# Longer loop bodies, block-diagonal bands laid by transfers, and image-innermost data in a convolution, attention and MLP kernel

## The edit

In both convolutions the bands arrive block-diagonal: four transfers to a group, each to 32 partitions and in runs of 32 values, write into a buffer `band_raw` that POOL cleared once at the start of the stage. ACT copies it whole (768 columns) to the high part, DVE subtracts to get the low part, and the mask and POOL's products are gone. The stores move from SP's queue to ACT's. The data in `x_hi` and `x_lo` stand as column, row, image, so that the matmul reads 12 runs of 28; ACT and DVE read `x_raw` with a step of one image (288 bytes) between neighbours, and `finish` writes `res` with such a step. A loop body is 18 groups. The second convolution reads y itself, in pieces of 288 bytes, and `y_conv` is gone.

In the queries' stage all chunks are written out without a loop, x is loaded ahead of the weights, the transposes of the previous chunk come ahead of the convolved tokens on PE, and on ACT and DVE the pieces of the normalisation are put between the pieces of the outputs. In the attention the loop body is 10 heads, `turn` comes three steps later, the first 42 units use `ps_m` and both halves of `ps_s` in turn, and the clearing at the start is of the rows needed only, partly on POOL. The projection and the norm are written out without loops, and the projection's output buffer holds two chunks.

```diff
-def conv_stage(nc, tag, cmask, src, taps, affine, dst, nb=B):
-    LAST = PG // 3 - 1
+def conv_stage(nc, tag, src, taps, affine, dst, nb=B):
+    TURN = 18
+    FULL_TURNS = (PG - 3) // TURN
+    REST = 3 + FULL_TURNS * TURN
...
+        band_raw = sb("band_raw", [P, 3, 6, PC, PS])
-        x_hi = sb("x_hi", [P, 3, nb, RB + 2, WB + 2], F32R)
+        x_hi = sb("x_hi", [P, 3, WB + 2, RB + 2, nb], F32R)
...
-                at_least(sp, tap_lo_made, g - 2)
-                sp.dma_start(tap_raw[:, k], taps[g]).then_inc(tap_in[k], 16)
+                at_least(sp, band_lo_made, g - 2)
+                for c in range(PC):
+                    rows = slice(c * PS, (c + 1) * PS)
+                    sp.dma_start(band_raw[rows, k, :, c, :], taps[g, rows].rearrange("p (o s) -> p o s", s=PS)).then_inc(tap_in[k], 16)
...
+            def band(g, k):
+                act.wait_ge(tap_in[k], (uses(g, k) + 1) * PC * 16)
+                at_least(act, conv_done, g - 2)
+                act.activation(band_hi[:, k], band_raw[:, k], ACT.Copy).then_inc(band_hi_made, 1)
...
+            def store(g, k):
+                act.wait_ge(res_made, g + 1)
+                act.dma_start(dst_v[g], res[:, k].rearrange("p b r w -> p (b r w)")).then_inc(stored[k], 16)
             def body(g, k):
                 if within(g + 1):
-                    tap(g + 1, (k + 1) % 3)
+                    band(g + 1, (k + 1) % 3)
+                if not isinstance(g, int) or g >= 2:
+                    store(g - 2, (k + 1) % 3)
...
-                act.activation(x_hi[:, k, :, 1:RB + 1, 1:WB + 1], x_raw[:, k], ACT.Copy).then_inc(x_hi_made, 1)
+                act.activation(inner(x_hi, k), x_raw[:, k].rearrange("p b r w -> p w r b"), ACT.Copy).then_inc(x_hi_made, 1)
                 if not isinstance(g, int) or g >= 1:
                     finish(g - 1, (k + 2) % 3)
...
+            def band(g, k):
+                dve.wait_ge(band_hi_made, g + 1)
+                at_least(dve, conv_done, g - 2)
+                dve.tensor_tensor(band_lo[:, k], band_raw[:, k], f32(band_hi[:, k]), ALU.subtract).then_inc(band_lo_made, 1)
...
-                                             x[:, k, :, o:o + RB + 1, e:e + WB],
+                                             x[:, k, e:e + WB, o:o + RB + 1, :].rearrange("p w r b -> p w (r b)"),
...
 # qkv_stage, DVE
+                if begins:
+                    statistics(it * 2)
+                if ends:
+                    v_low(s, j, 0)
+                if begins:
+                    inverse(it * 2)
+                    normal(0, j, 0)
...
 # attend_stage
+    TURN_LAG = 4
+    TURN = 10
+    AHEAD = STEPS - MAX_FROM
...
-                with eng.Fori(0, (NHEAD - 2) // 2) as i:
+            with eng.Fori(0, (NHEAD - 2) // TURN) as i:
+                for j in range(1, TURN + 1):
+                    body(i * TURN + j, j % 2, main=True, prev=True, nxt=True)
...
+        def max_bank(h, u):
+            if isinstance(h, int) and h == 0 and u < AHEAD and u % 3:
+                return ps_s[:, u % 3 - 1, :, 0:CHUNK]
+            return ps_m[:, :, 0:CHUNK]
...
-                    if nxt and n == FOLD_0_AT + 1:
+                    if nxt and n == FOLD_0_AT + TURN_LAG:
                         turn(h + 1, 1 - par, 0)
...
-            dve.memset(f32(q[:]), 0.0).then_inc(made_dve, 1)
-            dve.memset(f32(k_hi[:]), 1.0).then_inc(made_dve, 1)
-            dve.memset(f32(k_lo[:]), 0.0).then_inc(made_dve, 1)
+            for g in range(2):
+                dve.memset(f32(q[32:64, g]), 0.0).then_inc(made_dve, 1)
+                dve.memset(f32(k_hi[32:64, g]), 1.0).then_inc(made_dve, 1)
+                dve.memset(f32(k_hi[96:128, g]), 1.0).then_inc(made_dve, 1)
...
 # project_stage, SP
-                    if s % 3 == 2:
-                        at_least(sp, conv_stored, n * CT * 16)
-                        for t in range(CT):
-                            sp.dma_start(y_conv[t * P:(t + 1) * P, n % 2 * HALF_S:(n % 2 + 1) * HALF_S, n // 2],
-                                         yt[:, n % 2, t].rearrange("p (s n) -> p s n", n=RUN)).then_inc(conv_stored, 16)
```

More of the change, by code:

```diff
@@ L133, in groups, with inner, uses @@
                 body(g, g)
[L134 to L138, removed]
+            with eng.Fori(0, FULL_TURNS) as i:
+                for k in range(TURN):
+                    body(i * TURN + 3 + k, k % 3)
+            for g in range(REST, PG):
+                body(g, g % 3)
+        def inner(t, k):
+            return t[:, k, 1:WB + 1, 1:RB + 1, :]
         def within(g):
             return not isinstance(g, int) or g < PG
+        def uses(g, k):
+            return (g - k) // 3
         block = ctx.enter_context(nc.Block())
@@ L163, in _ @@
             load(2)
[L164 to L168, removed]
+            for g in range(3, PG):
+                load(g)
             for k in range(3):
@@ L236, in _ @@
             dve.wait_ge(zeroed, 2)
-            tap(0, 0)
+            band(0, 0)
             groups(dve, body)
@@ L335, in chunks @@
                 body(it, it)
-            if nb > 1:
-                with eng.Fori(1, nb) as i:
-                    for j in range(NCH):
-                        body(i * NCH + j, j)
+            for it in range(NCH, S):
+                body(it, it % NCH)
             for it in (S, S + 1):
@@ L841, in load @@
                 b, h = g // HEADS, g % HEADS
-                if not first:
+                if first:
+                    sp.wait_ge(made_dve, MADE)
+                else:
                     sp.wait_ge(q_k_hi_in, g * 64)
@@ L1030, in scores @@
                 at_least(pe, e_made, h * STEPS + n - 1)
+                if isinstance(h, int) and h == 0 and n < 2:
+                    for odd in range(2):
+                        pe.wait_ge(mx_red[odd], AHEAD // 2)
                 for t in range(2):
@@ L1227, in _ @@
             turn(0, 0)
-            turn(1, 1)
-            mul(0, 0)
-            with pe.Fori(1, S // 2) as i:
-                turn(i * 2, 0)
-                mul(i * 2 - 1, 1)
-                turn(i * 2 + 1, 1)
-                mul(i * 2, 0)
-            mul(S - 1, 1)
+            for it in range(1, S):
+                turn(it, it % 2)
+                mul(it - 1, (it - 1) % 2)
+            mul(S - 1, (S - 1) % 2)
 def mlp_stage(nc, ident, ones, n1, w1_src, w2_src, b1, grn_g, grn_b, b2, y, out, nb=B):
```

335 lines of the change are left out of this document (170 added, 165 removed).

## What the kernel has to compute

```python
local = depthwise_conv7x7(x, conv_w)             # 384 channels, each by itself
local = local * inv + (bn_beta - bn_mean * inv)
qkv   = layernorm(x_flat) @ qkv_w.T + qkv_b      # 8 heads of 48
q     = q + layernorm(local_flat)
out   = softmax(q @ k.T * scale) @ v             # 2304 tokens, 4 images
x     = x_flat + out @ proj_w.T + proj_b
y     = depthwise_conv7x7(x, dw_w) + dw_b
y     = gelu(layernorm(y) @ w1 + b1)
y     = grn(y)
x     = x + y @ w2 + b2
```

## The kernel as it stood

| | us |
|---|---|
| median of 3 runs (6360.73 to 6371.66) | 6369.9 |
| the profiled execution | 6360.69 |
| its span, first to last instruction | 6358.9 |
| PE busy | 5634.9 (89%) |
| DVE busy | 4063.4 (64%) |
| ACT busy | 3689.2 (58%) |
| POOL busy | 2452.6 (39%) |

### Its profile

How to read it: one execution, slowest core, us unless ns; L and a number is a source line. 1 busy time by engine, 2 the same in 40 slices (tenths; PEclk the granted TensorE clock), 3 DMA queues, 4 the chain that set the end, 5 groups by cost and what they waited for, 6 DMA issues and landing times. The chain is left out here.

```text
span 6358.9 us, 101253 instructions
## 1 busy us (share of the span) xinstructions
PE 5634.9 (89%) x31248; PEld 5316.8 (84%) x31248; DVE 4063.4 (64%) x6118; ACT 3689.2 (58%) x5612; POOL 2452.6 (39%) x1215
## 2 busy tenths in 40 slices
PE   8868885999999999999999999999867876999999
PEld 7867873998889898989898998889867866898888
DVE  7755554777767676776677777777436765545445
ACT  3334441787778777877787887778712334343333
POOL 5522220555555555555555555555403530000000
PEclk9989996999999999999999999999989998999999
DMA  3356554112121212121211212121194355111111
GB/s 105 109 141 198 186 182 104 27 28 50 28 50 28 50 28 50 28 44 34 43 35 27 50 28 50 28 50 28 45 258 135 110 132 162 42 38 53 34 46 45
DMA packets 533855, 462.26 MB, mean 73 GB/s; under 512 B 326432, under 2 KB 514528, under 8 KB 524000
## 3 DMA queue, kind: packets, MB, share of 16 engines
q1 hardware_dynamic: 455392, 441.55, 27.3%
q10 hardware_dynamic: 77952, 14.47, 1.3%
HBM read 266.88 MB, written 188.74 MB: 72 GB/s over the span
## 5 line engine op out<-in xcount | busy, mean ns | idle before, releaser
L879 POOL TENSOR_TENSOR a_e_lo<-a_e_full,a_e_hi 128x768 fp32r<-128x768 f32 x864 | 1910.3, 2211 | 1661.4 <-ACT a_e_hi L889 1596.5
L960 DVE TENSOR_REDUCE a_mx_part<-a_ps_m 128x2 f32<-128x768 f32 x1728 | 1655.0, 958 | 1006.0 <-PE a_ps_m L1019 915.8
L924 ACT ACTIVATE a_e_full<-a_ps_s 128x768 f32<-128x768 f32 x1728 | 1406.1, 814 | 661.2 <-PE a_ps_s L1034 588.1
L889 ACT ACTIVATE a_e_hi<-a_e_full 128x768 fp32r<-128x768 f32 x1728 | 1448.8, 839 | 0.0
L1034 PE MATMUL a_ps_s<-a_q,a_k_hi 113*128 113x384 f32 x3456 | 1187.6, 344 | 45.9 <-issue 44.8
L1034 PE MATMUL a_ps_s<-a_q,a_k_lo 113*128 113x384 f32 x3456 | 1182.8, 342 | 0.0
L1019 PE MATMUL a_ps_m<-a_k_hi,a_q 112*128 112x384 f32 x3456 | 926.1, 350 | 113.8 <-DVE a_mx_part L960 77.5
L1048 PE MATMUL a_ps_o<-a_e_hi,a_v 128*97 128x384 f32 x3456 | 924.9, 349 | 8.8 <-ACT a_o_t L895 7.3
L1048 PE MATMUL a_ps_o<-a_e_lo,a_v 128*97 128x384 f32 x3456 | 895.6, 341 | 0.0
L953 DVE TENSOR_TENSOR a_e_lo<-a_e_full,a_e_hi 128x768 fp32r<-128x768 f32 x864 | 860.7, 996 | 39.6 <-ACT a_e_hi L889 39.6
L1019 PEld LDWEIGHTS a_ps_m<-a_k_hi,a_q 112*128 112x128 f32 x3456 | 648.8, 195 | 151.7 <-DVE a_mx_part L960 115.3
(11 more groups left out here) (148 smaller groups left out, 7687.6 us busy)
## 6 DMA issues: line engine op xcount, KB each, us to landing
local<-c_res SPq DMA_DIRECT2D x192, 168.0 KB, 2.1
v<-n_v SPq DMA_DIRECT2D x24, 1152.0 KB, 4.4
a_k_hi<-k_hi SPq DMA_DIRECT2D x64, 432.0 KB, 9.7
a_k_lo<-k_lo SPq DMA_DIRECT2D x64, 432.0 KB, 15.4
a_v<-v SPq DMA_DIRECT2D x32, 864.0 KB, 14.1
c_tap_raw<-in_taps SPq DMA_DIRECT2D x192, 96.0 KB, 2.1
c_x_raw<-in_x_conv SPq DMA_DIRECT2D x96, 144.0 KB, 2.2
n_xc<-in_x SPq DMA_DIRECT2D x24, 576.0 KB, 5.9
```

Source lines behind the costliest of these rows:

```text
L879: pool.tensor_tensor(e_lo[:, e], e_full[:, e], f32(e_hi[:, e]), ALU.subtract).then_inc(lo_pool, 1)
L889: act.activation(e_hi[:, slot(par, n)], e_full[:, slot(par, n)], ACT.Copy).then_inc(e_hi_made, 1)
L924: act.activation(e_full[:, slot(par, n)], ps_s[:, n % 2, :, 0:CHUNK], ACT.Exp, scale=float(HD) ** -0.5).then_inc(e_made, 1)
L960: dve.tensor_reduce(mx_part[:, par, t, 2 * pair:2 * pair + 2], ps_m[:, :, 0:CHUNK], AX.X, ALU.max).then_inc(mx_red[u % 2], 1)
```

## On the chip

New time over old: 0.913, so faster.

The changed kernel takes 5817.1 us (median of three runs, 5813.6 to 5818.2), against 6369.9 before: a ratio of 0.913, 95% interval 0.911 to 0.916. The forecast was 5815 and its range 5690 to 5990. The total is met within 2 us, but its terms are not: five of them are off by 6 to 46 us, in both directions, and the errors cancel. That they cancel to 2 us is luck. So the question of this study is not whether the sum came out, but what each term really was.

A forecast was written before the change was run, and what follows sets the result against it. PE was taken as the limit almost everywhere, kept waiting differently in each stage. Savings of 108 (convolutions), 95 (queries), 112 + 132 + 41 (attention) and 60 (projection) sum to 548, giving 5815 us, range 5690 to 5990.

The forecast's parts named there:

- (d): Convolutions: reads and writes with a step of 288 or 336 bytes add 0.3 us to the chain.
- the prediction's own formula: Convolutions: the period is the larger of PE's 2.85 and (2.85 + 3.2)/2, chain with register work, giving 3.05 us.
- (f): Convolutions: five loads a group on SP at no more than 0.43 us each; late band load adds 0.2.
- (h): Convolutions: the body of 18 groups jumps back four times at 5 us each, 20 lost per convolution.
- (a): Convolutions: with POOL's band gone, `x_lo` falls from a median of 1.726 us to 0.45.
- (e): Convolutions: matmuls reading 12 runs, not 28, start every 0.158 us for 0.177, so 18 take 2.85.
- The turns: Attention: a `turn` three steps later finds `ps_x` free, saving 63 x 2.1 = 132 us.
- The jumps: Attention: ten heads to a body leave 2 jumps of 14, saving 12 x 9.3 = 112 us.
- Run ahead and projection: Run ahead limited by DVE, 41 us saved; projection without `y_conv` stores at 6.5 a chunk, 60 saved.
- Four transfers landing in series: Convolutions, rival: band transfers land one after another, 5.25 us a group, 6230 in all; chance 0.05.
- Strided steps that make the kernel slower: Convolutions, rival: 912 strided elements cost time each; from 7 ns an element the kernel is slower; chance 0.03.
- Fetching inside long bodies: Attention, rival: the 14 waits belong to fetching a long body's code, so 112 is not saved, 5927; chance 0.09.

The follow-up runs named there:

- c_swap: Changed kernel with SP issuing each group's four band loads ahead of its x load in both convolutions: 5772 us.
- c_turn3: Changed kernel with three groups to a loop body in both convolutions instead of 18: 5794 us, runs from 5779 to 5809.
- c_plain: Changed kernel with the convolutions' data kept in image, row, column order, x load still ahead of the band loads: 5775 us.
- q_old: Changed kernel with the queries' stage in the old order and the weights loaded ahead, all chunks still written out: 5943 us.
- a_lag1: Changed kernel with the attention's turn one step behind its fold, as in the kernel before: 5944 us.
- a_turn2_late: Changed kernel with two heads to an attention body and SP's load of a head four steps later, after the jump: 5837 us.
- a_turn30: Changed kernel with 30 heads in one attention body, so no jump back: 5771 us.
- q_loop: Changed kernel with the queries' new order, but images 1 to 3 in a loop of six chunks: 5783 us.

## Afterwards

### Why the prediction was right in the sum and wrong in its terms

**Convolutions: 65 for 108.** The prediction put 2 x 74 on the period and took 2 x 20 off for the jumps; measured are 29 + 36 (95 periods, 3.81 to 3.50 and 3.81 to 3.43), and no jump. Three steps failed.

- (d), the strides, was taken at 0.3. The copies by line and shape between 13 and 345 us (busy us, mean ns, idle before), for ACT and for DVE:

```profile
L177 ACT ACTIVATE c_res<-c_acc,c_shift,c_scale 128x336 f32<-128x336 f32 x94 | 93.3, 993 | 61.9 <-PE c_acc L259 61.5
L172 ACT ACTIVATE c_band_hi<-c_band_raw 128x768 fp32r<-128x768 f32 x94 | 79.5, 846 | 37.3 <-DMA c_band_raw<-in_taps 36.2
L192 ACT ACTIVATE c_x_hi<-c_x_raw 128x288 fp32r<-128x288 f32 x94 | 70.0, 745 | 0.2
```

```profile
L217 DVE TENSOR_TENSOR c_x_lo<-c_x_raw,c_x_hi 128x288 fp32r<-128x288 f32 x95 | 66.1, 696 | 185.4 <-ACT c_x_hi L192 178.4 <-PE c_acc L259 7.0
```

The finish takes 0.99 for 0.63, `x_hi` 0.745 for 0.442, `x_lo` 0.70 for 0.448. Together that is 0.91, about 1 ns for each of the 912 elements, and three times the 0.3. In the prediction's own formula the chain is then 3.2 + 0.6, less the 0.2 of (f), which c_swap takes away: 3.6, and the period (2.82 + 3.6)/2 = 3.21, near c_swap's 3.27. On this point the Trainium skill was nearer than the prediction: SBUF — State Buffer, section "Door 1: The DMA port swizzle", says that an access to a new line of 16 bytes pays a penalty; it gives no size, and the prediction's reading of it, a loss of 0.7 us of chain, is nearer than 0.3 to the 0.91 that the trace shows. It is not the doubling as which it was given, though: by the prediction's own 0.53, 0.44 and 0.45 that is 1.4.
- (f), the band loads, was costed by their landing (2.1 after each issue, which the trace has at 2.4) and by an issue of at most 0.43. The issue takes 0.60 (2.5 for four), and the band loads wait behind the x load, which waits for `x_lo`. That turns the transfers into a round of 6.9 that carries 0.2 us a group: 39 us by the periods of c_swap, 45 by its time.
- (h), the jumps of the long body, was taken at 20 a stage. No interval at a jump stands out, and c_turn3 has nothing near it.

The sum has a slip besides: register work of 0.2 a group was added once to a chain that covers two groups, so only 0.1 a group of it is in the 3.05, some 19 us over both convolutions. Of the terms that hold, (a) is shown by c_plain: with POOL's product gone and the plain order `x_lo` takes 0.46.

The credit (e) for the matmul's longer runs, 0.34 a group, was sized rightly and of no use: PE was not the limit, and the same order made the chain longer. c_plain shows the balance, 42 us to the bad.

**Queries: 141 for 95.** The mechanism was right (q_old), the size was not. A chunk was put at 20.0 by way of caution, though the prediction had worked out 18.7 for PE's work at full clock. With PE never free, the chunk takes 18.3; 22 chunks at 6.0 less are 132, and the other 9 lie at the stage's ends. There the prediction counted nothing for the earlier load of x. PE's wait for it, before and after, shows 13.5:

```profile
PE n_ps_tok L530 <- DMA n_xc<-in_x: 21.0, 1, 21.0
```

```profile
PE n_ps_tok L574 <- DMA n_xc<-in_x: 7.5, 1, 7.5
```

Once each wait of a stage is removed, the estimate is PE's own work at 2.4 GHz, with nothing added.

**Attention: 228 for 244.** The turns gave 134 of the predicted 132 (a_lag1). The jumps gave 93 for 112: 14 x 9.0 less 2 x 16.6. What failed is that a jump's price was carried over as a constant. Most of it is a wait beside other transfers (a_turn2_late), by the packets for code, and it went from 9.0 to 16.6 in the changed kernel.

**Run ahead and projection: 47 for 41, 70 for 60.** Both mechanisms held. The run ahead was limited by DVE as predicted (DVE busy for 35.45 of 38). In the projection a chunk was put at 6.5, and it is: 857 instructions, 36 to a chunk, are 23.8 chunks in 155 us. The 10 beyond the predicted 60 lie at the stage's ends, which the prediction did not cost. The run ahead has no run of its own; its account rests on the lengths and the busy time.

**The rivals.** Four transfers landing in series: no. They land 2.4 after their own issue, and the page DMA: Bandwidth & Descriptors of the Trainium skill ("Rules for kernel authors") is half right here: small transfers did cost overhead, but as issue time on SP, 0.60 each for 24 KB, and not as transfers one after another. Strided steps that make the kernel slower: the mechanism is real, at 1 ns an element more where 7 were needed. Fetching inside long bodies: no wait without a releaser is over 1.4 us inside the thirty heads of straight code of a_turn30, but the rival named for the jumps the cause that the packets speak for.

### What to carry to other kernels

Look where a loop jumps back and what transfers start in that microsecond: an engine may go on late beside them, and moving the load by a few steps gave most of what a body five times as long gave (184 and 204 us here). Before an access is reordered to help one engine, find out which round sets the period, and charge the new strides to every engine in that round. A total that comes out right is no proof of its terms: lengths by stage are.

### What the runs showed of the hardware

- A jump back in the attention's loop cost 4.7 us on average with the head's load kept out of it, and 4 to 18 when 3.5 MB of loads started with it (on average 8.0 in q_loop, 9.0 in the kernel before, 16.6 in the changed one). The Trainium skill (Advanced Engine Details and Errata, section "ISA Cache") gives an engine 32 KB for instructions (TensorE 128 KB), in lines of 256 instructions, and only two lines; no run here counts such lines. The trace of the changed kernel shows 79 packets of instructions between 1100 and 1900 us, in the attention, and ten between 13 and 345, in the first convolution.
- An edit in one stage changed the time of another that was not touched: the queries' loop took 25 us off the attention. A comparison of totals would have booked that to the queries.
- A copy of fp32 whose neighbours lie 288 or 336 bytes apart took about 1 ns an element more, on ACT and on DVE, which is 51 to 70% more for 288 to 336 elements (0.99 for 0.63, 0.745 for 0.437, 0.70 for 0.46, against c_plain).
- A subtraction of 768 columns on DVE took 0.95 us, and 1.75 on average when it started inside the same work on POOL (kernel before, 813 and 51 of them).
- Matmuls that read 12 runs instead of 28 for 336 columns start every 0.155 us for 0.177.
